# Expert numbers read one tile at a time, diagonals made in the tile loop, and two residual adds moved to another engine

### What does this kernel compute?

```python
h = _layernorm(x) * (1 + ca) + sa
x = x + ga * attention(h)                    # a scan over 1024 tokens
h = _layernorm(x) * (1 + cb) + sb
rw, sel = top_k(h @ router_w.T + expert_bias, 2)
rw = softmax(rw)
# ffn(h, e): silu(h @ w1[e].T) * (h @ w3[e].T) @ w2[e].T
out = shared_ffn(h) + sum_k rw[:, k] * ffn(h, sel[:, k])
x = x + gb * out
```

### What was edited?

VectorE reads one expert number ahead of each weight copy, and makes the first three copies earlier, before three shared-expert products. It makes all the diagonals in the third turn of the tile loop, one (128x512) after each of the first ten weight copies, where four blocks' were made at the end by VectorE and one block's by ScalarE. GpSimd takes the addition of x for blocks 1 and 3. In the periods ScalarE copies the routed rows and takes k before it norms x for a later block. The fillers of TensorE (matrix products whose result nobody reads) change: 10 instead of 7 while it waits for the last results, none between the sums, and two more in the last period.

```diff
@@ -81,9 +81,10 @@
 AHEAD, COPIED, BEHIND_D = 2, 3, 2
 LOAD = 2
 SPREAD = 4
-KEEP = 7
+KEEP = 10
 SUMS = (0, 2, 4, 6, 7)
-DIAG_LATE = 4
+OTHERS = (1, 3, 5)
+DIAG_TURN = 2
 
 
 def build(nc, x, cmod, attw, wg12, w13T, w2T, bias, consts, ids, tiles, pads, H, out):
@@ -428,6 +429,10 @@
             return (h2T_even, h2T_odd[:, :])[b % 2]
 
         ORDER = (1, 2, 3, 4, 0)
+
+        def dve_adds(b):
+
+            return b - sum(o < b for o in OTHERS[:-1])
 
         def turns(eng, body):
 
@@ -522,11 +527,14 @@
             for b in range(NB):
                 sp.dma_start(y_in[b].rearrange("p k n -> p (k n)"), y_tiles[b]).then_inc(s_yin[b], 16)
             for b in range(NB - 1):
-                sp.wait_ge(s_out3, b + 1)
+                if b in OTHERS[:-1]:
+                    sp.wait_ge(s_out3_pool, OTHERS.index(b) + 1)
+                else:
+                    sp.wait_ge(s_out3, dve_adds(b) + 1)
                 sp.dma_start(out_tiles[:, b * NT:(b + 1) * NT, :], xall[:, b * NT:(b + 1) * NT, :]).then_inc(s_store, 16)
             for n in range(2):
                 end = (NB - 1) * NT + n * NT // 2
-                sp.wait_ge(s_out3, NB + n)
+                sp.wait_ge(s_out3, dve_adds(NB - 1) + n + 1)
                 sp.dma_start(out_tiles[:, end:end + NT // 2, :], xall[:, end:end + NT // 2, :]).then_inc(s_store, 16)
             sp.wait_ge(s_store, 16 * (NB + 1))
 
@@ -840,7 +848,9 @@
                 keep_busy(abank, 1)
                 up(z, 2)
                 gather(b, 0)
+                keep_busy(abank, 1)
                 gather(b, 1)
+                keep_busy(abank, 1)
                 up(z, 3)
                 means(b, NB, a)
                 project_out(b, a)
@@ -951,17 +961,16 @@
                 ins.then_inc(s_sum, 1)
 
             for n, b in enumerate(SUMS[:-1]):
-                pe.wait_ge(s_diag, n + 1)
+                pe.wait_ge(s_diag, 2 * n + 2)
                 pe.wait_ge(s_yin[b], 16)
                 sum_tiles(n, sum_banks[n], 0, NT)
-                if n < 3:
-                    keep_busy(at[0], 2)
-            pe.wait_ge(s_diag_late, 1)
+            last = len(SUMS) - 1
+            pe.wait_ge(s_diag, 2 * last + 2)
             pe.wait_ge(s_yin[NB - 1], 16)
             pe.wait_ge(s_fin, 1)
-            sum_tiles(DIAG_LATE, sum_banks[0], 0, NT // 2)
+            sum_tiles(last, sum_banks[0], 0, NT // 2)
             pe.wait_ge(s_fin, 3)
-            sum_tiles(DIAG_LATE, sum_banks[1], NT // 2, NT)
+            sum_tiles(last, sum_banks[1], NT // 2, NT)
 
         @block.scalar
         def _(act):
@@ -1117,10 +1126,10 @@
 
             def period(i):
                 on(modulate_1, i + 1)
+                on(take_rows, i - 3)
+                on(take_k, i + 1)
                 if i > 1:
                     on(normalise_x1, i + 2)
-                on(take_rows, i - 3)
-                on(take_k, i + 1)
                 on(silu_chunk, i - 3, 2)
                 on(square_o, i - 1)
                 on(silu_chunk, i - 3, 3)
@@ -1221,11 +1230,6 @@
             turns(act, body)
 
             act.wait_ge(s_wt, NB)
-            for k in range(2):
-                for t in range(NT):
-                    col = (NB - 1) * NT + t
-                    ins = act.activation(diag[NB - 1][:, k, t, :], ident[:, :], ACT.Copy, scale=wt[:, k, col:col + 1])
-            ins.then_inc(s_diag_late, 1)
             for b in range(NB):
                 if b not in SUMS:
                     act.wait_ge(s_yin[b], 16)
@@ -1413,10 +1417,22 @@
 
             turns(pool, body)
 
-            others = [b for b in range(NB) if b not in SUMS]
-            for n, b in enumerate(others):
+            def add_rows(n):
+                b = OTHERS[n]
                 pool.wait_ge(s_scaled, n + 1)
                 pool.tensor_tensor(total[:, b, :], y_in[b][:, 0, :], y_in[b][:, 1, :], ALU.add).then_inc(s_added, 1)
+
+            def add_x(n):
+                b = OTHERS[n]
+                pool.wait_ge(s_fin, b + 1)
+                x_b = xall[:, b * NT:(b + 1) * NT, :].rearrange("p t n -> p (t n)")
+                pool.tensor_tensor(x_b, total[:, b, :], x_b, ALU.add).then_inc(s_out3_pool, 1)
+
+            add_rows(0)
+            add_rows(1)
+            add_x(0)
+            add_rows(2)
+            add_x(1)
 
         @block.vector
         def _(dve):
@@ -1740,6 +1756,14 @@
                     roots(i + 2, NT * H + NT, NSQ, NB, i, i)
                     product(i - 2, 1)
 
+            experts_w13 = w13_all[:, :, :].rearrange("p e n -> p (e n)")
+
+            def copy_w13(q, u):
+                j = q * U + u
+                e = dve.value_load(tile_expert[0:1, bass.ds(BEHIND_D + j, 1)], min_val=0, max_val=NEXP - 1)
+                wait(dve, s_tf1, j - RING + 1)
+                dve.tensor_copy(w13_own[:, u % RING, :], experts_w13[:, bass.ds(e * 2 * HID, 2 * HID)]).then_inc(s_tw, 1)
+
             def drain():
                 a, b, c = NB - 3, NB - 2, NB - 1
                 link = Chain(dve, s_tab, 0)
@@ -1767,6 +1791,10 @@
                 tiles_past(link)
                 product(c, 0)
                 table_of_tiles(link)
+                dve.wait_ge(s_table, 1)
+                dve.wait_ge(ld["experts"], LD["experts"])
+                for u in range(COPIED):
+                    copy_w13(0, u)
                 product(c, 1)
                 product(c, 2)
                 product(c, 3)
@@ -1775,21 +1803,6 @@
             for i in range(1, NB):
                 period(i)
             drain()
-
-            expert_of = {}
-            experts_w13 = w13_all[:, :, :].rearrange("p e n -> p (e n)")
-
-            def load_experts(a, z):
-                numbers = nc.values_load_multi_w_load_instructions(
-                    tile_expert[0:1, bass.ds(BEHIND_D + a, z - a)], engines=(mybir.EngineType.DVE,), min_val=0,
-                    max_val=NEXP - 1, skip_runtime_bounds_check_because="the table holds minima with NEXP - 1")[1]
-                for n in range(z - a):
-                    expert_of[a + n] = numbers[n]
-
-            def copy_w13(q, u):
-                j = q * U + u
-                wait(dve, s_tf1, j - RING + 1)
-                dve.tensor_copy(w13_own[:, u % RING, :], experts_w13[:, bass.ds(expert_of[j] * 2 * HID, 2 * HID)]).then_inc(s_tw, 1)
 
             def gated(q, u):
                 j = q * U + u
@@ -1798,26 +1811,22 @@
                 dve.tensor_tensor(t_GT[:, u % RING, :], ff[u % RING][:, HID:2 * HID], t_silu[:, u % 2, :], ALU.mult) \
                     .then_inc(s_tGT, 1)
 
+            def diagonal(b, k):
+
+                dve.tensor_tensor(diag[b][:, k, :, :], ident[:, :].unsqueeze(1).broadcast_to([P, NT, P]),
+                                  wt[:, k, b * NT:(b + 1) * NT].unsqueeze(2).broadcast_to([P, NT, P]), ALU.mult).then_inc(s_diag, 1)
+
             def body(q, start, end):
-                if q and q % LOAD == 0:
-                    load_experts(q * U + COPIED, min((q + LOAD) * U + COPIED, TILES))
+                if q == DIAG_TURN:
+                    dve.wait_ge(s_wt, NB)
+                    dve.wait_ge(s_xsh, NB)
                 for u in range(size(q)):
                     gated(q, u)
                     step(copy_w13, q, u, COPIED, start, end)
-
-            dve.wait_ge(s_table, 1)
-            dve.wait_ge(ld["experts"], LD["experts"])
-            load_experts(0, LOAD * U + COPIED)
-            for u in range(COPIED):
-                copy_w13(0, u)
+                    if q == DIAG_TURN and u < 2 * len(SUMS):
+                        diagonal(SUMS[u // 2], u % 2)
+
             turns(dve, body)
-
-            def diagonals(b):
-
-                for k in range(2):
-                    ins = dve.tensor_tensor(diag[b][:, k, :, :], ident[:, :].unsqueeze(1).broadcast_to([P, NT, P]),
-                                            wt[:, k, b * NT:(b + 1) * NT].unsqueeze(2).broadcast_to([P, NT, P]), ALU.mult)
-                ins.then_inc(s_diag, 1)
 
             def gain_sum(b, a, z):
 
@@ -1826,7 +1835,7 @@
                     dve.wait_ge(s_sum, n + 1)
                     summed = sum_banks[n % len(sum_banks)][:, :]
                 else:
-                    dve.wait_ge(s_added, [n for n in range(NB) if n not in SUMS].index(b) + 1)
+                    dve.wait_ge(s_added, OTHERS.index(b) + 1)
                     summed = total[:, b, :]
                 dve.tensor_tensor(total[:, b, :].rearrange("p (t n) -> p t n", n=P)[:, a:z, :],
                                   summed.rearrange("p (t n) -> p t n", n=P)[:, a:z, :],
@@ -1838,14 +1847,11 @@
                 dve.tensor_tensor(x_b, total[:, b, :].rearrange("p (t n) -> p t n", n=P)[:, a:z, :], x_b, ALU.add).then_inc(s_out3, 1)
 
             dve.wait_ge(s_gains, 1)
-            dve.wait_ge(s_wt, NB)
-            dve.wait_ge(s_xsh, NB)
-            for b in SUMS[:DIAG_LATE]:
-                diagonals(b)
             gain_sum(0, 0, NT)
             for b in range(1, NB - 1):
                 gain_sum(b, 0, NT)
```

(5 more changed lines are left out.)

### Where does the old version spend its time?

The page is one execution under the profiler, slowest core; times in us unless marked ns, Lnnn a source line. Parts: engine busy times, 40 slices in busy tenths (PEclk is TensorE's granted clock), DMA queues, the critical chain, the costliest instruction groups (busy, mean ns, idle before and its releaser), DMA issues.

```text
span 404.9 us, 8065 instructions
## 1 busy us (share of the span) xinstructions
PE 373.2 (92%) x2277; PEld 263.4 (65%) x2277; DVE 289.2 (71%) x796; ACT 192.6 (48%) x528; POOL 238.3 (59%) x275
## 2 busy tenths in 40 slices
PE   8989997899999999999799989879997999999695
PEld 4434453554747647576373747679997998999274
DVE  5788899889999999999997756145544552654445
ACT  3454235356583755637243352135554554555270
POOL 1243224574868858688686767626664666566421
PEclk9999999999999999999998899989999999999989
DMA  8564726654534434444330113123332333241395
GB/s 241 125 151 95 247 56 179 183 142 121 137 96 100 117 87 115 108 102 117 88 80 15 47 40 89 49 61 89 92 91 72 91 90 94 67 104 49 107 363 177
DMA packets 35884, 45.31 MB, mean 112 GB/s; under 512 B 5370, under 2 KB 22658, under 8 KB 35698
## 3 DMA queue, kind: packets, MB, share of 16 engines
q1 hardware_dynamic: 31522, 35.92, 33.8%
q0 software_dynamic: 4320, 8.89, 6.8%
HBM read 17.03 MB, written 12.03 MB: 72 GB/s over the span
## 4 chain that ended last, share of the span: by engine, by line
PE 46%; POOL 10%; issue 9%; DVE 8%; ACT 4%; DVEq 2%; DMA 2%; POOLq 0%; ACTq 0%; SPq 0%
PE ff L910 15%; PE ff L738 9%; POOL qS L1245 4%; PE ybank L921 4%; PE obank L921 3%; POOL h_dram L1267 3%; DVE S L1541 2%; PE ff L949 2%; DVEq L1783 2%; PE obank L758 2%; PE at L902 2%; PE ybank L689 2%; PE at L540 1%; ACT xn L1040 1%; DVE work L1659 1%
## 5 line engine op out<-in xcount | busy, mean ns | idle before, releaser
L1245 POOL TENSOR_TENSOR qS<-S,qT 128x512 f32<-128x512 f32 x56 | 71.6, 1281 | 61.1 <-DVE S L1541 37.6
L1410 POOL DMA_INDIRECT y_dram<-S x71 | 70.5, 992 | 44.0 <-ACT S L1208 40.9
L910 PE MATMUL ff<-vs,w_own 128*128 128x128 f32 x568 | 76.8, 279 | 2.8 <-DVE w_own L1792 2.2
L910 PEld LDWEIGHTS ff<-vs,w_own 128*128 128x128 f32 x568 | 70.6, 195 | 3.3 <-issue 3.3
L1798 DVE TENSOR_TENSOR qS<-ff,S 128x256 f32<-128x256 f32 x71 | 30.1, 424 | 55.5 <-ACT S L1202 43.9
L1267 POOL DMA_INDIRECT h_dram<-h,target_i x56 | 56.6, 1010 | 15.2 <-issue 15.2
L1202 ACT ACTIVATE S<-ff 128x256 f32<-128x256 f32 x71 | 27.2, 383 | 51.4 <-PE ff L910 46.9
L1528 DVE TENSOR_TENSOR at<-vs,obank 128x512 f32<-128x512 f32 x64 | 43.7, 684 | 0.3
L593 PE MATMUL ff<-hT,watt 128*128 128x512 f32 x76 | 41.0, 623 | 3.1 <-ACT decay L989 2.2
L1541 DVE TENSOR_TENSOR_SCAN S<-decay,S,at 128x512 f32<-128x512 f32 x32 | 40.8, 1274 | 0.7
L1541 DVE TENSOR_TENSOR_SCAN S<-decay,at 128x512 f32<-128x512 f32 x32 | 38.8, 1215 | 0.8
(11 more groups left out here) (248 smaller groups left out, 695.0 us busy)
## 6 DMA issues: line engine op xcount, KB each, us to landing
vs<-vT SPq DMA_DIRECT2D x64, 256.0 KB, 3.1
S<-h_dram SPq DMA_DIRECT2D x71, 64.5 KB, 1.9
xall<-in_x SPq DMA_DIRECT2D x8, 256.0 KB, 5.6
w_all<-in_w13T SPq DMA_DIRECT2D x8, 256.0 KB
w_all<-y_dram SPq DMA_DIRECT2D x4, 512.0 KB, 5.2
w_own<-y_dram SPq DMA_DIRECT2D x4, 512.0 KB, 8.8
out<-xall SPq DMA_DIRECT2D x7, 256.0 KB, 2.3
w_sb<-in_w2T SPq DMA_DIRECT2D x1, 1280.0 KB, 7.8
```

The source lines that it names most:

```text
L910: ins = pe.matmul(ff[u % RING][:, c * P:(c + 1) * P], w13_own[:, u % RING, c * P:(c + 1) * P], t_rows[:, u % RING, :], start=True, stop=True)
L1245: pool.tensor_tensor(qS[:, v, :], S[:, v, :], qT[:, b % 2, :], ALU.mult).then_inc(s_qS, 1)
L1410: pool.indirect_dma_start(out=y_dram[:, :], out_offset=bass.IndirectOffsetOnAxis(ap=rows[:, u, P:P + 1].bitcast(I32), axis=0), in_=y_sb[:, ...
```

### What were the times without the change?

| What the profile shows of the kernel before | us |
|---|---|
| median of three runs | 406.63 |
| the profiled execution, its time | 406.71 |
| the profiled execution, its span | 404.9 |
| TensorE busy (share of the span) | 373.2 (92%) |
| VectorE busy | 289.2 (71%) |
| GpSimd busy | 238.3 (59%) |
| ScalarE busy | 192.6 (48%) |
| VectorE busy in 100 to 180 us (periods) | 74.9 of 80 |
| TensorE busy in 290 to 330 us (tiles) | 37.65 of 40 |
| VectorE busy in 290 to 330 us (tiles) | 19.47 of 40 |
| VectorE waiting for a silu before a gated product, 63 times | 43.9 |
| granted TensorE clock in 210 to 230 us, share of full | 0.88 |

### What happened to the run time?

Faster: a run takes 2.6% less time than it did.

The changed kernel takes 394.01 us (median of six runs, 393.38 to 396.59) where the kernel before takes 406.75 us (median of six, 401.41 to 407.06). The ratio is 0.9735 with a 95% interval of 0.9674 to 0.9796; it agrees with the quotient of the means (394.63 and 405.36 us), not with that of the two medians. The profiled executions took 395.84 us after and 406.71 us before, with spans of 394.0 and 404.9 us, so 10.9 us can be followed in the traces.

The account below looks back on a forecast made before the run. TensorE was taken to pace the tile loop at 1.45 us per tile, VectorE most of the periods. Terms 3.3 + 1.5 + 1 + 1.3 + 0.5 - 1 = 6.6 us, plus a little more, gave 399.5 us, range 394.5 to 404 us.

Parts of the forecast that it names:

- Two stalls in the tile loop: TensorE's waits of 2.05 and 1.26 us after VectorE's batch reads in the tile loop would go: 3.3 us gained.
- The first batch: VectorE's 5.83 us batch read ahead of the first copies, partly covered by down products, would go: about 1.5 us gained.
- A read for 0.22 us: Reading one expert number costs VectorE about 0.22 us (5.83 / 27), fitting into its 0.70 us idle per tile.
- The feared 1 us per read: Opposite case: single reads cost about 1 us, VectorE paces all 71 tiles, 20 us or more, near 420 us.
- Ten diagonals in the loop: Ten diagonals of 0.68 us in the third turn make TensorE lag 2.4 us, more than half hidden: 1 us lost.
- The sum of 1.69 us per tile: Third turn, VectorE: product 0.42, copy 0.37, number 0.22 and diagonal 0.68 us, where TensorE needs 1.45 us.
- Diagonals at the end: Diagonals VectorE made at the end stood in the shadow of the last loads; removing them alone gives nothing.
- Two additions moved to GpSimd: At the end, two additions of 0.66 us leave VectorE's last chain: 1.3 us gained.
- Early copies and a denser end: The early copies and denser end would give a little more beyond the summed 6.6 us; no separate size stated.
- Routed rows before the norm: In the periods, copying routed rows first removes the gather's 0.68 us wait: 1 us gained over the whole pipeline.
- Fillers in the last period: Fillers in the last period may lift TensorE's clock of 0.88: 0.5 us gained.

### Why was the prediction right in direction and too small?

The main cause of the gain is that VectorE no longer reads the experts' numbers in batches. With the single reads alone the kernel took 397.93 us where the kernel before, timed in turns with it, took 403.07 us (median of six runs, 400.47 to 405.95), and the stretch from the logits (the router's product) of the last block to the last expert product shortened as much as in the full change (6.90 and 7.00 us in the profiled executions); with the batches put back the changed kernel took 400.26 us instead of 394.01 us. In the profiled executions the waits on the batches account for 5.4 of the 10.9 us.

The prediction summed 6.6 us and said 399.5 us, 394.5 to 404 us, with 0.42 for faster by over 2% and 0.49 for within 2%, so the likelier side by its own chances did not come. The median came out at 394.01 us, half a microsecond below that range. The direction held, and so did the main mechanism; terms of the sum failed.

- **Two stalls in the tile loop, 3.3 us.** Right: the loop from the fourth tile on shortened from 103.90 to 100.05 us, 3.85 us.
- **The first batch, 1.5 us.** Right for the stall itself: the first tile began 1.52 us earlier in its stretch. What it left out is the clock. In the kernel before the granted TensorE clock fell to 0.76 of full on average from 263 to 269 us, after a wait of 2.25 us, and from the first tile to the fourth it took 5.16 us instead of 3.53. With the batches put back the same wait was followed by a clock of 1.00. So this 1.63 us is in the profiled difference, but how often it falls is open. The first two tiles there, before the change:

```profile
265.78 1.79 PE L910 MATMUL ff<-vs,w_own 128*128 128x128 f32 x8 [2.25 <-DVE w_own L1792]
...
267.57 1.91 PE L910 MATMUL ff<-vs,w_own 128*128 128x128 f32 x8
```

- **A read for 0.22 us.** Too low, without harm. From a gated product to the next copy it was 0.34 us (307.45 to 307.79 us in the kernel before) and is 0.76 us (301.55 to 302.31 us with the single reads alone): 0.42 us per read where VectorE otherwise waits. In the third turn of the loop, where the diagonals keep it busy, the same distance is 0.49 us (300.98 to 301.47 us in the changed kernel), so a read shows as about 0.15 us there. Either way it fits into VectorE's time per tile, and TensorE keeps its 1.45 us. The feared 1 us per read, which would have paced all 71 tiles, did not come.
- **Ten diagonals in the loop, 1 us lost.** Wrong: nothing lost. From the fourth tile to the last the loop took 100.05 us with them and, with the diagonals alone put back at the end, 100.03 us. The sum of 1.69 us per tile added an operation's full duration to the next, but these operations overlap at their ends: product, copy and diagonal follow one another in 1.44 us, start to start, read included (a copy starts 0.34 us after a product of 0.42 us where no number is read).
- **Diagonals at the end "in the shadow of the last loads", 0 us.** Wrong, 1.37 us: the stretch from the last expert product to the end of the last scatter fell from 4.90 to 3.53 us. The diagonals ran beside GpSimd's last scatters, which took 1.28, 1.50 and 1.50 us with them and 0.97 us without. With the diagonals alone put back at the end the three scatters took 1.28, 1.51 and 1.50 us again. The prediction looked at VectorE, which had time there, and not at what VectorE ran beside.
- **Two additions moved to GpSimd, 1.3 us gained.** Wrong in sign. With the two additions back on VectorE the kernel took 392.6 us, 1.4 us less, and in the traces 1.0 us of that lies behind GpSimd's addition for block 3, where the move acts. The adds do leave VectorE's chain, but VectorE's operations beside them take 1.74 and 1.76 us for 0.69.
- **Early copies and a denser end, "a little more".** The early copies gave nothing: with the first three copies in their old place the first tile began as early (23.90 us behind the logits of the last block, both times). At the end TensorE's sums, with no fillers between them, were done 17.58 us after the last scatter instead of 21.05 us, and yet the stretch behind that scatter gained 0.06 us in all, because VectorE's chain then came last. No run separates the fillers from the rest there.
- **Routed rows before the norm, 1 us.** Right. The periods shortened from 102.85 to 101.96 us; the kernel with the single reads alone, in the old order, took 102.85 us there, and the three variants that keep the new order took 101.93 to 101.95 us. Of the changes only this order acts in that stretch. The gather, a product of the attention, had waited 0.68 us until ScalarE had copied the routed rows out of the bank `ff` that it writes; it now starts without a wait:

```profile
142.14 1.07 ACT L1082 ACTIVATE h<-ff 128x512 f32<-128x512 f32 x2
...
144.13 1.06 PE L638 MATMUL ff<-qS,gather_v 128*32 128x512 f32 x8
...
145.52 1.64 ACT L986 ACTIVATE xn<-xall,nmr,rstd 128x128 f32<-128x128 f32 x4
```

- **Fillers in the last period, 0.5 us by the clock.** Not shown. From the logits of block 5 to those of block 7 the stretch fell from 30.00 to 28.77 us and the clock rose from 0.89 to 0.94 (the column with a bare number behind the busy times, first before, then after the change). But the kernel with the single reads alone has no such fillers and shows a clock of 1.00 and 27.59 us (third row), and in the four traces with the fillers it was 28.36 to 28.77 us. The clock of this stretch changes between executions of one code, whatever its cause, and the fillers cannot be credited.

```profile
210.36:240.36 30.00, 28.72 (x136) 15.17 (x136) 20.21 (x93) 13.61 (x34) 21.43 (x31) 0.89 0.11 34
```

```profile
209.12:237.89 28.77, 26.77 (x137) 14.66 (x136) 20.24 (x93) 13.62 (x34) 21.42 (x31) 0.94 0.11 35
```

```profile
211.15:238.74 27.59, 25.60 (x136) 13.66 (x136) 20.21 (x93) 13.51 (x34) 21.29 (x31) 1.00 0.12 37
```

Three wrong terms nearly cancel, which is luck: the forecast took off 1 us for the diagonals in the loop, which cost nothing, left out 1.37 us for those at the end, and counted a gain of 1.3 us for the two additions, which cost 1.0 us. Without the two stretches where the clock differed (1.63 and 1.30 us) the profiled executions differ by 8.0 us, against the 7.1 us from 406.63 to 399.5 us.

The difference of the medians, 12.7 us, is 1.8 us larger than that of the two profiled executions, and against 403.07 us it is 9.1 us. Which stretch holds the rest is open, since the timed executions leave no trace. What is on record is the mean granted clock: in the kernel before it was 0.989 in the three runs of 400.47 to 401.63 us and 0.968 in the two of 409.63 and 409.86 us. In the changed kernel it does not order the times (0.985 at 393.38 us, 0.993 at 396.59 us).

### What carries over to other kernels?

A batch of register reads was one long stall here, on an engine that others wait for; read singly, each cost more (up to 0.42 us) but fitted into the idle time of a step, and this is worth checking whenever a loop's engine shows a few waits on nothing. Cost a sequence on one engine by the starts of its operations, not by the sum of their durations. Before moving work between VectorE and GpSimd, or beside the other's work, look at what the other runs at that moment: in this kernel the same pair of engines gave 1.37 us by being parted and took 1.0 us by being put side by side. And look whether the trace that a change is compared with is a typical execution: here up to 2.9 of 10.9 us went with a clock that changes between executions.

### What did the runs show of the hardware that was not expected?

VectorE's multiplication of two operands in SBUF took 1.74 us beside a GpSimd addition and 0.69 us alone, while one that reads PSUM and one operand in SBUF took 0.68 us (385.90 us) beside a GpSimd addition that ran from 385.39 to 387.10 us. The Trainium skill, page SBUF — State Buffer, section Who interferes with whom, says that a VectorE instruction with two SBUF inputs contends with a GpSimd instruction that reads SBUF, and that one with at most one SBUF input, outside the modes that it calls 2-port perf modes, does not; the trace agrees in both halves, with 1.74 us and 0.68 us. It is not always VectorE that pays: with the additions of x back on VectorE, the one that began at 382.73 us took 0.68 us, and GpSimd's addition that began at 382.93 us took 1.62 us instead of 1.27.

At the end of the kernel a GpSimd scatter took 1.50 us beside VectorE's diagonals, which are also made from two operands in SBUF, and 0.97 us without them, in every trace taken (three and three). In the third turn of the changed kernel's loop, where each diagonal began 0.4 us after a scatter had begun, the scatters kept 0.97 us (at 302.85 and 304.30 us, with diagonals at 303.27 and 304.71 us). So not every overlap costs, and which part of a scatter is held up is not shown.
